# Selective scan on eight cores: y by matmuls of four tokens, a rebuilt head, and the end of the softplus on GpSimd

## What was changed

The y sum takes four tokens in one matmul of 512 columns, instead of one token in 128 columns; of the 4 x 4 products of four tokens' C with four tokens' states the four wanted ones are picked when y is turned, by four matmuls in place of one transpose. The copy of the sums moves from VectorE to ScalarE and takes 512 columns. The last four operations of the softplus run on GpSimd from step 0 on. In the head the order of transfers is written out, A has buffers of its own, VectorE places half of the first chunk's inputs, the zeroing of `c_cols` comes later, and `x_ln` and `x_hat` are made by operations with a second tensor operand (broadcast).

```diff
+    QUAD = 4
+    QUADS = TC // (G * QUAD)
+    C_STEP = 32 + 2 * QUAD
...
-        c_cols = sb("c_cols", [P, 2, TC, 32])
+        c_cols = sb("c_cols", [P, 2, G, QUADS * C_STEP])
+        turn_y_by = sb("turn_y_by", [P, QUAD, H2, TC // QUAD])
...
-        y_tok = sb("y_tok", [P, P])
+        y_tok = sb("y_tok", [P, QUAD * P])
...
+            def first_steps():
+                next_x(Step(-3))
+                write_b(Step(-2))
+                load_b(Step(-1), 0)
+                next_x(Step(-2))
+                write_dx(Step(-2))
+                sp.wait_ge(rows_zeroed.handle, 1)
+                load_dx(Step(-1), 0)
+                write_delta(Step(-2))
+                load_a()
...
+            def quad_of(k, q, g):
+
+                first = 1 + QUAD * (G * q + g)
+                return state[:, k, :, first:first + QUAD].rearrange("p d m -> p m d")
...
-                pe.transpose(tr_ps[:, 0:P], y_tok[:, :], ident[:, :]).then_inc(y_turned.handle, 1)
+                pe.wait_ge(*st.of(z_made, 0, k - 2))
+                for m in range(QUAD):
+                    turned = tr_ps[:, 0:P].rearrange("p (h q m) -> p m h q", h=H2, m=QUAD)
+                    last = mm(turned[:, m, :, :], y_tok[:, m * P:(m + 1) * P], turn_y_by[:, m, :, :],
+                              start=True, stop=True)
+                last.then_inc(y_turned.handle, 1)
...
             def y_sum(st, k, s):
...
+                if s % 2:
+                    return
...
-                for n in range(2):
-                    for g in range(G):
-                        t = QT * g + 2 * s + n
-                        last = mm(y_ps[32 * g:32 * g + 32, 0:P], c_cols[:, kp, t, :], state[:, kp, :, 1 + G * (2 * s + n) + g],
-                                  start=(s == 0 and n == 0), stop=(s == UNITS - 1 and n == 1))
-                if s == UNITS - 1:
+                q = s // 2
+                for g in range(G):
+                    last = mm(y_ps[32 * g:32 * g + 32, :], c_cols[:, kp, g, 32 * q:32 * (q + 1)], quad_of(kp, q, g),
+                              start=(q == 0), stop=(q == QUADS - 1))
+                if q == QUADS - 1:
                     last.then_inc(y_summed.handle, 1)
...
                         for unit in first_units(st, slot):
-                            place_input(st, 1, unit, first_input_ps(unit))
+                            if unit % 2 == 0:
+                                place_input(st, 1, unit, first_input_ps(unit))
...
+            def copy_y(st, k):
+
+                act.wait_ge(*st.of(y_summed, 0, k - 1))
+                act.wait_ge(*st.of(y_turned, 0, k - 2))
+                sums = y_ps if 2 * st.r + k - 2 < CHUNKS - 1 else input_ps
+                act.activation(y_tok[:, :].rearrange("p (m g q) -> p m g q", m=QUAD, g=G),
+                               sums[:, 0:QUAD * P].rearrange("p (m q g) -> p m g q", m=QUAD, g=G),
+                               ACT.Copy).then_inc(y_copied.handle, 1)
...
-                dve.tensor_copy(y_tok[:, :].rearrange("p (g q) -> p g q", g=G),
-                                sums[:, 0:P].rearrange("p (q g) -> p g q", g=G)).then_inc(y_copied.handle, 1)
+            def place_first(s):
+
+                dve.wait_ge(input_filled.handle, s + 1)
+                dve.tensor_copy(state[:, 0, :, 1 + 2 * G * s:1 + 2 * G * (s + 1)],
+                                first_input_ps(s)[:, :].rearrange("p (t d) -> p d t", t=2 * G)
+                                ).then_inc(first_placed[1].handle, 1)
...
-                    dst = c_cols[rows, k, :, :].rearrange("p (g q) c -> p g (q c)", g=G)
-                    dve.tensor_copy(dst[:, :, h:h + 34 * (QT - 1) + 1:34],
+                    dst = c_cols[rows, k, :, :].rearrange("p g (q c) -> p g q c", c=C_STEP)
+                    dve.tensor_copy(dst[:, :, :, h:h + 2 * QUAD - 1:2],
                                     c_t[rows, st.r % C_RING, k * TC:(k + 1) * TC]
-                                    .rearrange("p (q g) -> p g q", g=G)).then_inc(c_placed.handle, 1)
+                                    .rearrange("p (q g m) -> p g q m", g=G, m=QUAD)).then_inc(c_placed.handle, 1)
...
-                if is_tile(r + OLD) and slot == (RECIP_U if r < 0 else RECIP_U + 1):
+                if r < 0 and is_tile(r + OLD) and slot == RECIP_U:
                     softplus_sum(dve, st)
...
-                    dve.tensor_scalar(x_ln[:, :], x_in[:, :], moments[:, 0, 0:1], rstd[:, 1, 0:1],
-                                      ALU.subtract, ALU.mult).then_inc(normed.handle, 1)
+                    dve.scalar_tensor_tensor(x_ln[:, :], x_in[:, :], moments[:, 0, 0:1],
+                                             rstd[:, 1, 0:1].to_broadcast([P, D]), ALU.subtract, ALU.mult)\
+                       .then_inc(normed.handle, 1)
...
-                if r == -LEAD + 1:
+                if r == -1:
                     pool.memset(c_cols[:, :, :, :], 0.0).then_inc(c_zeroed.handle, 1)
                     w2_diagonals()
+                if old and r >= 0:
+                    softplus_sum(pool, st)
                 carry(st, 0, 0)
```

More of the change, by code:

```diff
@@ L132, in build @@
         b_parts = sb("b_parts_sb", [P, 3, H2, P], BF16)
+        a_parts = sb("a_parts_sb", [P, 3, H2, P], BF16)
+        a_exp = sb("a_exp", [P, H2, NS])
         c_t = sb("c_t", [P, C_RING, P])
         dtr_t = sb("dtr_t", [RANK + 1, P])
-        y_tok = sb("y_tok", [P, P])
+        y_tok = sb("y_tok", [P, QUAD * P])
         z_t = sb("z_t", [P, H2, P])
@@ L189, in build @@
          setup_dve, setup_act, setup_done, a_split, a_written, a_loaded, ffn_setup, ffn_biased, diag_made,
-         ffn_ready) = (
+         ffn_ready, y_turn_ready) = (
             sig(name, 0) for name in (
@@ L193, in build @@
                 "c_zeroed", "setup_dve", "setup_act", "setup_done", "a_split", "a_written", "a_loaded", "ffn_setup",
-                "ffn_biased", "diag_made", "ffn_ready"))
+                "ffn_biased", "diag_made", "ffn_ready", "y_turn_ready"))
         exponent_filled = sig("exponent_filled", 16)
@@ L200, in build @@
         input_placed = sig("input_placed", 16)
+        first_placed = [sig(f"first_placed{p}", 0) for p in range(2)]
         scanned = sig("scanned", 16)
@@ L366, in split_delta, with dt_slot @@
             split(eng, st, sp_t[:, :, :], [delta_parts[:, a, :, :] for a in range(3)], delta_split)
+        def dt_slot(st, slot):
+            return PROJECT_DT_B + 1 if st.r == -LEAD else slot
         def dx_slot(st):
@@ L399, in load_a @@
                     sp.dma_start(a_dram[:, 3 * h:3 * h + 3, :].rearrange("o a (p c) -> p (o a) c", c=P),
-                                 b_parts[:, :, h, :]).then_inc(a_written.handle, 16)
+                                 a_parts[:, :, h, :]).then_inc(a_written.handle, 16)
                 sp.wait_ge(a_written.handle, 16 * H2)
@@ L470, in step @@
                 r = st.r
-                first = r == -1
                 load_delta(st, 1, 0)
[L473 to L477, removed]
+                load_b(st, 0)
                 load_dx(st, 0)
[L479 to L483, removed]
                 load_delta(st, 1, 1)
                 if is_tile(r + LEAD + 1):
[L487 to L492, removed]
+                    next_x(st)
                 if is_tile(r - 1):
@@ L502, in step, with next_x @@
                     sp.dma_start(out[(r - 2) * P:(r - 1) * P, :], y_out[:, :]).then_inc(out_stored.handle, 16)
[L503 to L508, removed]
+                sp.wait_ge(*st.of(delta_written, 1))
+                load_delta(Step(r + 1), 0, 0)
+                if is_tile(r + 2):
                     write_dx(st)
                     write_delta(st)
[L511 to L514, removed]
+                if is_tile(r + LEAD):
                     write_b(Step(r + 1))
-                if not first:
-                    load_delta(Step(r + 1), 0, 1)
-            run_steps(step)
+                load_delta(Step(r + 1), 0, 1)
+            def next_x(st):
+                sp.wait_ge(*st.of(normed, LEAD, 1))
+                load_x(st.r + LEAD + 1)
+            def first_steps():
[8 more added lines that the diff above has]
+                load_a()
+                sp.wait_ge(*Step(-1).of(delta_written, 1))
+                for half in range(2):
+                    load_delta(Step(0), 0, half)
+                load_b(Step(-1), 1)
+                load_dx(Step(-1), 1)
+                write_b(Step(-1))
+                next_x(Step(-1))
+                write_dx(Step(-1))
+                write_delta(Step(-1))
+                write_b(Step(0))
+            first_steps()
+            for i in range(TILES + LAG):
+                step(Step(i))
             for written in (out_stored, b_written, delta_written, dx_written):
@@ L533, in exponent @@
                 if last_chunk(st, k) and s == 1:
-                    pe.wait_ge(*st.of(input_placed, 0))
+                    pe.wait_ge(*st.of(input_placed, 0, UNITS))
                 if st.r == 0 and k == 0 and s == 0:
```

(93 more changed lines are left out.)

## The program it belongs to

```python
xn    = layernorm(layernorm(x)) * ln_w + ln_b          # x: (32, 512, 256), float32
proj  = xn @ w_xproj                                   # dt rank 64, B 64, C 64
delta = softplus(dtr @ w_dt + b_dt); A = -exp(A_log)   # 256 channels, 64 states
def step(h, (dt, bt, xt, ct)):                         # over 512 tokens
    h = exp(dt[..., None] * A) * h + (dt * xt)[..., None] * bt[:, None, :]
    y = einsum('bdn,bn->bd', h, ct)
x = x + (ys + ln(x) * Dp) @ w_out
x = x + ffn(layernorm(x))                              # per-channel hidden layer of 16, relu
```

## Baseline

| | before |
|---|---|
| time, median of 3 runs | 854.35 us (854.02 to 855.62) |
| profiled execution, its time / span of its slowest core | 856.0 / 853.9 us |
| busy: TensorE, VectorE, ScalarE, GpSimd | 695.7, 735.1, 623.8, 240.1 us |
| from one tile's `x` (line 1007) to the next, mid-run, by the chain | 405.08 to 454.50: 49.4 us |
| chain, mid-run: scans and VectorE operations | about 405 to 433 us |
| chain, mid-run: TensorE | about 433 to 454 us |

### Profiler output for the unedited kernel

One profiled execution on the slowest core, in us unless ns is written; L12 is line 12 of the kernel. 1 busy time (PEld: TensorE's weight loads), 2 busy tenths in 40 slices (PEclk: granted clock), 3 DMA queues, 4 the chain that ended last, 5 costly groups with the idle time before them and its releaser, 6 DMA issues.

```text
span 853.9 us, 17088 instructions; the slowest of 8 cores (844.5 to 853.9 us)
## 1 busy us (share of the span) xinstructions
PE 695.7 (81%) x6720; PEld 367.6 (43%) x6720; DVE 735.1 (86%) x761; ACT 623.8 (73%) x898; POOL 240.1 (28%) x176
## 2 busy tenths in 40 slices
PE   0547696979889797979889797988979798999995
PEld 0313343535444453535444453544435353444463
DVE  8316999998999989898988989898998989999981
ACT  0337696878968687887968687896868788887923
POOL 6411514150421515141241414042141514111010
PEclk9999798999999899999989999998999999999996
DMA  2322222222121112222112222212121221211000
GB/s 65 79 58 59 67 48 70 43 82 48 57 59 48 64 44 76 48 69 53 49 61 49 66 48 77 53 58 60 41 69 44 72 49 62 54 54 45 22 15 12
DMA packets 72003, 46.88 MB, mean 55 GB/s; under 512 B 56042, under 2 KB 62380, under 8 KB 71852
## 3 DMA queue, kind: packets, MB, share of 16 engines
q1 hardware_dynamic: 71924, 45.80, 19.4%
HBM read 34.05 MB, written 11.73 MB: 54 GB/s over the span
## 4 chain that ended last, share of the span: by engine, by line
PE 40%; DVE 39%; issue 11%; ACT 6%; SPq 2%; DMA 1%; POOL 0%; DVEq 0%; POOLq 0%; ACTq 0%
DVE state L910 26%; PE y_ps L593 14%; PE input_ps L554 8%; PE exponent_ps L541 6%; ACT decay L754 2%; DVE x_ln L984 2%; ACT state L742 2%; PE post_ps L716 2%; PE post_ps L692 1%; ACT hidden L842 1%; PE proj_ps L645 1%; PE proj_ps L642 1%; PE post_ps L723 1%; DVE xn_t L997 1%; PE proj_ps L656 1%
## 5 line engine op out<-in xcount | busy, mean ns | idle before, releaser
L910 DVE TENSOR_TENSOR_SCAN state<-decay,state 128x1040 f32<-128x1040 f32 x256 | 594.8, 2345 | 40.3 <-ACT decay L754 36.8
L742 ACT ACTIVATE state<-input_ps 128x1024 f32<-128x1024 f32 x252 | 284.4, 1129 | 132.8 <-PE input_ps L554 131.3
L593 PE MATMUL y_ps<-state,c_cols 128*32 128x128 f32 x3968 | 281.0, 411 | 81.3 <-DVE y_tok L929 74.3
L754 ACT ACTIVATE decay<-exponent_ps 128x1024 f32<-128x1024 f32 x252 | 265.3, 1053 | 14.5 <-PE exponent_ps L541 13.4
L593 PEld LDWEIGHTS y_ps<-state,c_cols 128*32 128x32 f32 x3968 | 125.2, 120 | 166.7 <-issue 135.9
L541 PE MATMUL exponent_ps<-delta_rows,a_rows 128*128 128x256 bf16 x1008 | 157.2, 280 | 19.5 <-ACT decay L754 19.0
L554 PE MATMUL input_ps<-dx_rows,b_rows 128*128 128x512 bf16 x504 | 161.2, 403 | 2.3 <-ACT state L742 2.3
L1054 POOL COPY state<-state 128x64 f32<-128x64 f32 x56 | 47.0, 839 | 367.7 <-DVE state L910 367.7
L541 PEld LDWEIGHTS exponent_ps<-delta_rows,a_rows 128*128 128x128 bf16 x1008 | 88.8, 100 | 84.5 <-ACT decay L754 57.7
L554 PEld LDWEIGHTS input_ps<-dx_rows,b_rows 128*128 128x128 bf16 x504 | 29.6, 99 | 111.4 <-issue 85.1
L355 POOL CAST delta_parts_sb<-sp_t 128x256 bf16<-128x256 f32 x15 | 33.6, 2241 | 88.6 <-DVE sp_e L351 88.6
(11 more groups left out here) (124 smaller groups left out, 553.9 us busy)
## 6 DMA issues: line engine op xcount, KB each, us to landing
b_rows<-b_parts SPq DMA_DIRECT2D x128, 72.0 KB
dx_rows<-dx_parts SPq DMA_DIRECT2D x128, 72.0 KB
delta_rows<-delta_parts SPq DMA_DIRECT2D x256, 36.0 KB
b_parts<-b_parts_sb SPq DMA_DIRECT2D x64, 48.0 KB, 1.9
dx_parts<-dx_parts_sb SPq DMA_DIRECT2D x64, 48.0 KB, 2.0
delta_parts<-delta_parts_sb SPq DMA_DIRECT2D x32, 96.0 KB, 2.2
x_in<-in_x SPq DMA_DIRECT2D x16, 128.0 KB, 2.3
x_res<-in_x SPq DMA_DIRECT2D x16, 128.0 KB, 2.2
```

Of the source, the lines that this page charges most:

```text
L593: last = mm(y_ps[32 * g:32 * g + 32, 0:P], c_cols[:, kp, t, :], state[:, kp, :, 1 + G * (2 * s + n) + g], start=(s == 0 and n == 0), stop= ...
L742: act.activation(state[:, (k + 1) % 2, :, 1 + 2 * G * s:1 + 2 * G * (s + 1)], filled[:, :].rearrange("p (t d) -> p d t", t=2 * G), ACT.Cop ...
L754: act.activation(decay[:, s % 4, :, 1:W], exponent_of(st, k, s)[:, :].rearrange("p (d t) -> p d t", t=TC), ACT.Exp).then_inc(decay_made.ha ...
L910: dve.tensor_tensor_scan(stretch, decay[:, s % 4, :, :].rearrange("p d t -> p (d t)"), stretch, 0.0, ALU.mult, ALU.add).then_inc(scanned.h ...
```

## On the chip

New time over old: 1.0438, so slower.

| | before | after |
|---|---|---|
| time, median | 854.73 us (854.02 to 855.62, 4 runs) | 892.18 us (891.52 to 892.83, 4 runs) |
| ratio, 95% interval | | 1.0438 (1.0419 to 1.0456) |
| first scan starts | 72.2 us | 65.4 us |
| mean tile, first to twelfth `x` | 48.9 us | 51.1 us |
| twelfth to fifteenth `x` (three tiles, no new tile's layer norm) | 125.7 us | 140.2 us |

The `x` of a tile (line 1007 before, 1057 after) is VectorE's first sum after the mix; twelve of them span 160.24 to 698.30 us before and 158.80 to 721.34 us after. The head gained 6.8 us. A tile lost 2.2 us on average, and each of the last three, which have no layer norm of a new tile and of which only the first still ends a softplus, nearly 5 us. TensorE's granted clock is not the reason: its mean on the slowest core was 0.951 before and 0.956 after.

What follows compares the result with a forecast made beforehand. Mid-run, VectorE was taken to limit a tile's first chunk and TensorE its second. Head -12 us and about -2.3 on each of some 14 tiles (-32, taken as 24): 854 - 12 - 24 = 818 us, range 793 to 840.

Steps and rivals of the forecast that it cites:

- about -0.3: Second chunk, TensorE: y sums -1.2 us a chunk against +0.9 us for the eight-instruction turn, about -0.3 us.
- 15%: Second chunk: y sums in a quarter of the instructions take some 15% off 8.4 us a chunk, -1.2 us.
- losing 2.3 us: Each of some 14 full tiles gets about 2.3 us shorter, -32 us, of which 24 were taken.
- the forecast of -2 us a tile from VectorE: First chunk: VectorE loses four softplus operations and a y copy, about -2 us a tile, counted as -1.7.
- the one way to slower: VectorE's copies into c_cols wait out GpSimd's softplus, 3 to 4 us a tile, about 868 us; slower had chance 0.05.
- the forecast of +0.9 us a chunk: Second chunk, TensorE: turning y by eight instructions instead of one costs +0.9 us.
- the forecast of -12 us: Head: x_ln with two operands not held, -10 us; first placement split between ScalarE and VectorE, maybe -2.
- my estimate of 2.4 us: First chunk: each softplus operation moved to GpSimd takes about 2.4 us, ten in all.
- the old 71 ns an instruction: Old kernel: a 128-column y instruction took about 71 ns of PE busy time, read as column groups partly overlapped already.

## Looking back

### Why the prediction was wrong

**The main cause is the grouping of y by four tokens.** It puts 2.0 us of y sums into every second slot and none into the next. The scan's input has one PSUM buffer, which ScalarE empties in 1.10 us; where a y sum of 1.05 us stood beside every placement, TensorE now waits for about every second one. Its idle time before the scan input rose from 2.3 to 63.1 us. With two tokens to a y matmul, so that every slot has 1.06 us of y sums again (and y is turned by two matmuls and not four), that wait was 1.1 us and the time 849.64 us instead of 892.18. With nothing but the order changed in the old kernel, two slots' y sums made in the first of the two, the time rose from 853.46 to 877.46 us, and the wait to 62.6 us.

**The step that failed** is "about -0.3" for the second chunk, "the new y matmuls stream as many columns as before, in a quarter of the instructions". Its sizes were not far off: a pair of slots took 2.0 us of y sums, where two slots had 2.1, some 5% less where I had forecast 15%. What I left out was where the time lies. I added up TensorE's busy time over a chunk; the chunk is a chain of TensorE and ScalarE, unit by unit, and the y sums were what TensorE did while ScalarE placed an input. The mean tile went from 48.9 to 51.1 us instead of losing 2.3 us.

**First chunk: the forecast of -2 us a tile from VectorE.** The four softplus operations did leave VectorE, 1.7 us, but the copies into `c_cols`, `x_ln` and `x_hat` went from 0.47, 0.41 and 0.35 us to 1.30, 1.00 and 0.83 beside GpSimd's softplus: 1.9 us, nothing gained. I had such a wait as the one way to slower, for the copies alone, and had expected the new form of `x_ln` with two operands not to be held. Beside the zeroing in the head it was not: 0.48 us. Beside GpSimd's softplus it was, and in mid-run each of the three pieces ended 0.06 to 0.28 us after an operation of GpSimd. The Trainium skill, page "SBUF — State Buffer", section "SBUF: two separate sides", says that VectorE with two SBUF inputs, against a GpSimd operation that reads SBUF, takes turns with it for a shared port pair, each for a whole instruction. The trace agrees in part: `x_ln` and `x_hat` were slowed beside sums, which read SBUF, and not beside the zeroing, which only writes it; but 0.28 us is less than the 0.49 and 0.43 us that they took with the softplus back on VectorE, so whole turns are not shown. The copies have one input and are not that case; by what rule they were held was not isolated.

The main loss isn't made here. In the changed kernel the softplus back on VectorE brought 881.52 us, 11 less; with two tokens to a y matmul it was 849.97 on VectorE and 849.64 on GpSimd. So GpSimd's softplus cost time only together with the lumps, the y sums of two slots in one. How it did so was not isolated. Nor is VectorE the only limit there: in the kernel with two tokens it was busy for 24.2 of the 24.6 us from one tile's `x` to the middle of the tile, and yet it holds 9% of the chain and TensorE 58%, where they held 39% and 40%, with the same mean tile of 48.9 us. Which limit kept the tile at that length was not isolated.

**Turn of y: the forecast of +0.9 us a chunk.** On the chain it took 0.81 us where the transpose took 0.11, near enough. With one of the four matmuls left the kernel took 880.25 us, 12 less.

**Adding up.** The lumps cost 24 us, measured in the old kernel. Taking the softplus off GpSimd gave back 11 and three of the turn's four matmuls 12 (10 and 11 by the ratios, each run against the old kernel on its own chip). That makes 45 to 47, less the 7 of the head 38 to 40, and 37 were measured. The fit is partly luck, for the parts don't add up tile by tile: in mid-run the lumps alone cost 0.7 us a tile and the two edits gave back 1.1 and 1.3, 3.1 in all, where 2.2 were lost; the last three tiles, with 14.5 us of the loss, neither edit made shorter (141.5 and 140.9 us, against 140.2), and the lumps alone cost 11.8 there. For half of a turn alone, or for the whole turn without lumps, there is no run.

**Head: the forecast of -12 us.** The 10.44 us of `x_ln` did go from the chain: in its new form it took 0.48 us, beside the same zeroing on GpSimd.

```profile
6.48 3.51 POOL L1124 MEMSET delta_rows<- 128x4096 f32 x1
...
6.57 0.48 DVE L1033 SCALAR_TENSOR_TENSOR x_ln<-x_in,moments,rstd 128x256 f32<-128x256 f32 x1 [0.90 <-POOL rstd L1137]
```

But the first scan came 6.8 us earlier and not 12: the chain of the new head waits for a weight's transfer (`bout_sb`) until 8.17 us, and later for SyncE's transfers one after another. This gain is real, and it is the one that is left: with two tokens to a y matmul the mean tile took 48.9 us as in the old kernel, and the kernel was 4 us faster.

**The chances.** 0.05 for slower rested on one rival, a wait on VectorE. That a TensorE-bound half could get longer with TensorE's work the same was not among them, though the old trace shows a y sum of 1.05 us beside a placement of 1.13.

### What to carry to other kernels

Where two engines hand one buffer back and forth, the work that one does meanwhile is part of the schedule: ask of any regrouping not only how much time it takes but in which slot it now stands, and what it stood beside. Bigger instructions with the same total can cost more than they save; here two tokens to a matmul kept the grain and four lost it, 42 us apart. And an operation moved to an idle engine is worth its time only if what stays behind runs as fast beside it.

### What the runs showed of the hardware that I had not expected

- Float32 matmuls of 32 output rows to four column groups run in rounds: one instruction of each of the four groups starts within 0.1 us, and the other four together some 0.9 us later. A sum over two groups took 1.93 us and one over four 1.95 to 2.1. The Trainium skill, page "TensorEngine Tiling (Array Packing)", section "Tiling Modes", says that tiles work independently and can run matmuls in parallel; the four that start in 0.1 us agree. I had read the old 71 ns an instruction as partial overlap.
- One 512-column instruction of such a round took about 0.97 us (half of 1.93), while two ordinary 256-column float32 instructions (line 728) took 0.43 us on the chain. Whether that comes from the column group or from reading `state` at steps of a row was not isolated.
- GpSimd's sums of 256 elements took 0.73 us (line 353) or 2.44 us (line 364) in the same kernel; my estimate of 2.4 us for each of the four softplus operations was from the latter kind alone. The four took 1.37, 0.73, 0.73 and 0.93 us, 3.8 in all where I had counted ten.
- The form of a VectorE operation decided what it waited for: `x_ln` with one tensor operand took 10.44 us beside GpSimd's zeroing, with two 0.48 us beside the same zeroing, and 1.00 us beside GpSimd's sums.
